# Row maxima moved within SBUF, the first batch's inputs alone before its scores, and the last batch's expert rows summed on TensorE

## The edit

The turned maxima go from `mT` straight to the operand's rows by SyncE's queue, in place of two transfers by GpSimd's queue by way of `scr_m` in DRAM. The first steps' `scores_q` are part of the plan, from unit -10, and the inputs of batches 1 to 3 are spread over units -8 to 36. For the last batch the expert rows stay in SBUF: x is put into a PSUM bank by a product with the identity (`hold_x`), and for each expert four products with a matrix of zeros and ones (`take`, `rejoin`) add its 80 rows to the tokens that they belong to; `finish` copies the bank.

```diff
-LEAD = 2
-TURN_AT = 0
+LEAD = 10
+TURN_LEAD = 5
@@ SyncE (max_turn and max_rows by GpSimd's queue are gone, m_out too)
+            def max_rows(L, s):
+                b, g = divmod(s, NG)
+                sp.wait_ge(m_copied, L * STEPS + s + 1)
+                for par in range(2):
+                    row = par * HALF + MAX_ROW
+                    sp.dma_start(qop[row:row + 3, b % 2, 2 * g:2 * g + 2,:].rearrange("p j (i q) -> p (j i) q", i=NI),
+                                 mT[24 * par:24 * (par + 1), s % 2,:]).then_inc(m_in[g], 16)
@@ TensorE
+            def hold_x():
+                pe.wait_ge(x_done, RESIDUAL[1, 0, LAST] + 1)
+                pe.wait_ge(pv_copied, LAYERS * STEPS)
+                mm(pvb[:], ident[:], x[:, LAST * NI:,:].rearrange("p i c -> p (i c)"), start=True, stop=False)
+            def rejoin(e):
+                n = SENT * NE + e
+                pe.wait_ge(takes_ready, e + 1)
+                pe.wait_ge(y_ready, y_ops(n + 1))
+                for i in range(NI):
+                    last = mm(pvb[:, i * C:(i + 1) * C], takes[:, e, i * P:(i + 1) * P], y_rows[n % Y_BUFFERS][:, 0:C],
+                              start=False, stop=(e == NE - 1 and i == NI - 1))
+                last.then_inc(rejoined, 1)
@@ VectorE, expert_turn
+                if g == SENT:
+                    V.scalar_tensor_tensor(out=y_rows[n % Y_BUFFERS][:, 0:C], in0=u[0:CAPACITY, 0, 0:C],
+                                           scalar=slot_w[:, e, LAST:LAST + 1], in1=gates[0:CAPACITY, B + LAST, 1,:],
+                                           op0=ALU.mult, op1=ALU.mult).then_inc(y_ready, 1)
+                    return
@@ VectorE
+            def take(e):
+                v.wait_ge(last_slots, 2)
+                V.tensor_scalar(takes[:, e,:], iota_t, home_f[:, e:e + 1], None, ALU.is_equal).then_inc(takes_ready, 1)
             def finish(b):
                 xb = x[:, tiles_of(b),:]
+                if b == LAST:
+                    v.wait_ge(rejoined, NE)
+                    v.wait_ge(x_done, RESIDUAL[1, 1, b])
+                    V.tensor_copy(xb.rearrange("p i c -> p (i c)"), pvb[:]).then_inc(x_done, 1)
+                    return
@@ attention_plan
     for gs in range(LAYERS * STEPS):
-        if gs >= LEAD:
-            for u in range(UNITS):
-                put(when(gs) - UNITS * LEAD + u, "scores_q", *divmod(gs, STEPS), u)
+        for u in range(UNITS):
+            put(when(gs) - LEAD + u, "scores_q", *divmod(gs, STEPS), u)
...
-    for gs in range(LEAD - 1, LAYERS * STEPS):
-        turned = when(gs) - UNITS * (LEAD - 1) + TURN_AT
-        put(turned, "max_turn", *divmod(gs, STEPS))
-        put(turned + 1, "max_rows", *divmod(gs, STEPS))
+    for gs in range(LAYERS * STEPS):
+        put(when(gs) - TURN_LEAD, "max_turn", *divmod(gs, STEPS))
+        put(when(gs) - TURN_LEAD, "max_rows", *divmod(gs, STEPS))
@@ order
-    first = []
-    for s in range(LEAD):
-        first += [("scores_q", 0, s, k) for k in range(UNITS)]
-        if s < LEAD - 1:
-            first += [("max_turn", 0, s), ("max_rows", 0, s)]
-    out += [("modulation", 1)] + with_extras(first, two[3:] + [("operands", 0, 1, g) for g in range(NG)] +
-                                             [("tokens",)] + [stage for both in zip(n[2], n[3]) for stage in both if stage != SPACE])
-    spread(more, 0, 13, input_stages(0, 2))
+    out += [("modulation", 1)]
+    spread(more, 2 - LEAD, 6, two[3:] + [("operands", 0, 1, g) for g in range(NG)])
+    spread(more, 4, 7, [("tokens",)] + [stage for both in zip(n[2], n[3]) for stage in both if stage != SPACE])
+    spread(more, 7, 18, input_stages(0, 2))
...
-    spread(more, 20, 35, input_stages(0, 3))
+    spread(more, 23, 36, input_stages(0, 3))
...
+    def kept(e):
+        return [("expert_turn", SENT, e), ("take", e)]
...
+    for e in range(NE + 2):
+        out += (hidden(SENT * NE + e + 1) if e + 1 < NE else []) + (outputs(SENT * NE + e) if e < NE else []) + \
+            (kept(e - 1) if 0 < e <= NE else []) + ([("rejoin", e - 2)] if e > 1 else [])
+        if e == NE:
+            out += [("bring", g) for g in range(SENT)] + [stage for b in range(LAST) for stage in (("finish", b), ("store", b))]
+    out += [("finish", LAST), ("store", LAST)]
```

More of the change, by code:

```diff
@@ L58 @@
 Y_BUFFERS = 4
+SENT = len(GROUPS) - 1
+LAST = B - 1
 REST = NE - 1
@@ L231, in build @@
         token_rows = nc.dram_tensor("token_rows", (2 * B * T, C), F32, kind="Internal").ap()
-        scr_m = nc.dram_tensor("scr_m", (B, NG, 48, P), BF16, kind="Internal").ap()
         ld_x = [sem(f"ld_x{b}") for b in range(B)]
@@ L254, in build @@
         reduced, msplit, m_copied = sem("reduced"), sem("msplit"), sem("m_copied")
-        m_out, m_in = [sem(f"m_out{g}") for g in range(NG)], [sem(f"m_in{g}") for g in range(NG)]
+        m_in = [sem(f"m_in{g}") for g in range(NG)]
         weights, pv_done, pv_copied = sem("weights"), sem("pv_done"), sem("pv_copied")
@@ L270, in build @@
         hidden1, yT_ready, y_ready = sem("hidden1"), sem("yT_ready"), sem("y_ready")
+        last_slots, takes_ready, rejoined = sem("last_slots"), sem("takes_ready"), sem("rejoined")
         homed = [sem(f"homed{k}") for k in range(Y_BUFFERS)]
@@ L292, in homes, with y_ops @@
             return sum(16 * len(GROUPS[m // NE]) for m in range(n % Y_BUFFERS, n + 1, Y_BUFFERS))
+        def y_ops(n):
+            return 2 * min(n, SENT * NE) + max(n - SENT * NE, 0)
         starts = {name: sum(n for _, n, _ in PACKS["rest"][:k]) for k, (name, _, _) in enumerate(PACKS["rest"])}
@@ L312, in weights_of @@
             return both[:, 0:FC[0] * P], both[:, FC[0] * P:2 * FC[0] * P].rearrange("p (k n) -> p k n", k=FC[0])
+        takes = pw[0:CAPACITY, 0:NE,:]
+        iota_t = pw[0:CAPACITY, NE,:]
         y_rows = [t[0:CAPACITY, k,:] for t in (full, rot) for k in range(2)]
@@ L468, in bring @@
             def bring(g):
+                assert g < SENT
                 for n in range(g * NE + NE - Y_BUFFERS, (g + 1) * NE):
@@ L479, in store @@
                 sp.dma_start(ov[b], x[:, b * NI:(b + 1) * NI,:]).then_inc(stored, 16)
-            work = dict(split_part=split_part, operands=operands, load_rest=load_rest, load_moe=load_moe,
+            work = dict(max_rows=max_rows, split_part=split_part, operands=operands, load_rest=load_rest, load_moe=load_moe,
                         rest_table_rows=rest_table_rows, blank_rows=blank_rows,
@@ L562, in expert_home @@
                 pool.wait_ge(slot_w_ready, GROUPS[g][-1] + 1)
-                pool.wait_ge(y_ready, 2 * (n + 1))
+                pool.wait_ge(y_ready, y_ops(n + 1))
                 for nth, b in enumerate(GROUPS[g]):
@@ L581, in lat @@
                 nc.gpsimd.tensor_tensor(lrstd[:], lve[:], negh[:], ALU.pow).then_inc(lat_rstd, 1)
[L583 to L598, removed]
             def split_part(L, b, n, k):
@@ L611, in split_part @@
                         .then_inc(split[n], 1)
-            work = dict(far_rows=far_rows, clear=clear, stat=stat, lat=lat, max_turn=max_turn, split_part=split_part,
-                        max_rows=max_rows, scatter0=scatter0, gather0=gather0, scatter=scatter,
+            work = dict(far_rows=far_rows, clear=clear, stat=stat, lat=lat, split_part=split_part,
+                        scatter0=scatter0, gather0=gather0, scatter=scatter,
                         expert_home=expert_home)
@@ L695, in max_turn @@
                     gp = gs - 2
-                    act.wait_ge(m_out[gp % NG], 16 * (gp // NG + 1))
+                    act.wait_ge(m_in[gp % NG], 32 * (gp // NG + 1))
                 nc.scalar.activation(mT[:, s % 2,:], src[0:48,:].bitcast(BF16)[:, 0:P], ACT.Copy)\
@@ L1121, in expert_turn @@
                 n = g * NE + e
-                u = next_pair(y_ready, 2 * n + 1)
+                u = next_pair(y_ready, y_ops(n) + 1)
                 pe.wait_ge(yT_ready, n + 1)
@@ L1133, in _ @@
                         dispatch0=dispatch0, hidden0=hidden0_of, outputs0=outputs0, tokens=tokens, dispatch=dispatch,
-                        expert_hidden=expert_hidden, expert_out=expert_out, expert_turn=expert_turn)
+                        expert_hidden=expert_hidden, expert_out=expert_out, expert_turn=expert_turn, hold_x=hold_x, rejoin=rejoin)
             for name, *at in ORDER:
@@ L1545, in expert_turn @@
                 if n >= Y_BUFFERS:
-                    v.wait_ge(homed[n % Y_BUFFERS], homes(n - Y_BUFFERS))
+                    before_it = n - Y_BUFFERS
+                    if before_it < SENT * NE:
+                        v.wait_ge(homed[n % Y_BUFFERS], homes(before_it))
+                    else:
+                        v.wait_ge(rejoined, before_it - SENT * NE + 1)
+                if g == SENT:
[3 more added lines that the diff above has]
+                    return
                 bs = slice(GROUPS[g][0], GROUPS[g][-1] + 1)
@@ L1552, in expert_turn, with token_row, last_tokens @@
```

(46 more changed lines are left out.)

## The computation

```python
for L in range(2):
    sa, ca, ga, sb, cb, gb = modulation(silu(c[L]) @ wmod[L])
    h = layernorm(x) * (1 + ca) + sa
    x = x + ga * attention[L](h)        # L0: latent keys and rope; L1: low-rank updates of the weights
    h = layernorm(x) * (1 + cb) + sb
    x = x + gb * experts[L](h)          # top 2 of 8: relu(h W1 + b1) W2 + b2, times the router's weight
# attention: softmax over keys 0..q of q k / sqrt(8), in float32
# experts[1]: each expert takes at most 512 / 8 * 1.25 = 80 tokens of a batch; the rest add nothing
```

## The kernel as it stood

| what | value |
|---|---|
| time, median of 3 | 670.09 us |
| the profiled execution, its time and span | 671.1 us, 668.9 us |
| TensorE, matmuls busy | 516.6 us (77%) |
| VectorE, ScalarE, GpSimd busy | 408.7, 320.0, 228.4 us |
| mean granted TensorE clock | 0.827 |
| share of the chain that ended last: TensorE, VectorE, DMA, GpSimd | 44%, 18%, 17%, 7% |
| in that chain: scr_m<-mT, qop<-scr_m | 7%, 5% |

### Its profile

How to read it: one execution, slowest core, us unless ns; L and a number is a source line. 1 busy time by engine, 2 the same in 40 slices (tenths; PEclk the granted TensorE clock), 3 DMA queues, 4 the chain that set the end, 5 groups by cost and what they waited for, 6 DMA issues and landing times.

```text
span 668.9 us, 14974 instructions
## 1 busy us (share of the span) xinstructions
PE 516.6 (77%) x5665; PEld 332.2 (50%) x5665; DVE 408.7 (61%) x1158; ACT 320.0 (48%) x690; POOL 228.4 (34%) x291
## 2 busy tenths in 40 slices
PE   3775996878879997975687589967868878589991
PEld 2443554334446654653564256633434344268891
DVE  4677785687777676435966465687677762231314
ACT  1211564445467675750376357644545646235540
POOL 5003220112431365054235421154521621407752
PEclk9655798888799998995899789987898997779755
DMA  7464246773731442177235622662241100501133
GB/s 210 109 173 134 65 127 175 180 173 95 231 124 47 110 122 72 55 203 210 67 103 163 188 66 64 170 173 72 56 122 52 45 3 10 148 8 42 41 118 103
DMA packets 86983, 74.04 MB, mean 111 GB/s; under 512 B 10176, under 2 KB 79219, under 8 KB 86900
## 3 DMA queue, kind: packets, MB, share of 16 engines
q1 hardware_dynamic: 79744, 65.65, 35.4%
q0 software_dynamic: 7168, 7.44, 4.0%
HBM read 45.86 MB, written 30.79 MB: 115 GB/s over the span
## 4 chain that ended last, share of the span: by engine, by line
PE 44%; DVE 18%; DMA 17%; issue 8%; POOL 7%; ACT 4%; SPq 1%; POOLq 0%; DVEq 0%; ACTq 0%
PE pvb L983 8%; DMA scr_m<-mT 7%; DMA qop<-scr_m 5%; PE bank L1108 4%; PE bank L1116 4%; PE bank L959 4%; PE pair L1081 3%; PE bank L1070 3%; PE pair L930 3%; DMA kop<-scr_k 2%; PE pair L993 2%; DVE routed L1223 2%; POOL slot_rows L526 2%; PE bank L855 2%; DVE negmax L1307 2%
## 5 line engine op out<-in xcount | busy, mean ns | idle before, releaser
L687 ACT ACTIVATE pw<-bank 128x512 f32<-128x512 f32 x320 | 173.9, 598 | 103.6 <-PE bank L965 100.5
L983 PE MATMUL pvb<-pw,vaug 128*32 128x512 f32 (+3 forms) x1024 | 110.1, 507 | 3.1 <-ACT oT L709 2.7
L959 PE MATMUL bank<-qop,kop 55*128 55x384 bf16 (+3 forms) x512 | 74.6, 324 | 44.6 <-DMA qop<-scr_m 35.4
L1307 DVE TENSOR_REDUCE negmax<-pair 128x2 f32<-128x1024 f32 x64 | 78.2, 1222 | 46.5 <-PE pair L936 46.5
L930 PE MATMUL pair<-kop,qop 55*128 55x384 bf16 (+3 forms) x512 | 77.1, 335 | 33.1 <-DMA kop<-scr_k 20.4
L1309 DVE TENSOR_REDUCE negmax<-pair 128x2 f32<-128x768 f32 x64 | 61.3, 957 | 35.2 <-PE pair L936 33.9
L959 PEld LDWEIGHTS bank<-qop,kop 55*128 55x128 bf16 x512 | 25.8, 95 | 83.6 <-DMA qop<-scr_m 37.8
L588 POOL DMA_DIRECT2D scr_m<-mT x32 | 19.1, 598 | 127.9 <-ACT mT L697 127.9
L597 POOL DMA_DIRECT2D qop<-scr_m x64 | 34.1, 538 | 80.7 <-DMA scr_m<-mT 80.7
L936 PEld LDWEIGHTS pair<-bits,wide 64*128 64x128 bf16 x1024 | 49.2, 104 | 18.0 <-issue 8.5
L965 PEld LDWEIGHTS bank<-bits,wide 64*128 64x128 bf16 x1024 | 47.7, 101 | 15.5 <-issue 5.4
(11 more groups left out here) (219 smaller groups left out, 993.1 us busy)
## 6 DMA issues: line engine op xcount, KB each, us to landing
shared<-rest_rows SPq DMA_DIRECT2D x28, 321.0 KB
qop<-scr_q SPq DMA_DIRECT2D x64, 102.0 KB
scr_q<-parts SPq DMA_DIRECT2D x48, 128.0 KB, 2.9
scr_k<-parts SPq DMA_DIRECT2D x48, 128.0 KB, 2.4
kop<-scr_k SPq DMA_DIRECT2D x64, 96.0 KB
token_rows<-blank SPq DMA_DIRECT2D x1, 2048.0 KB
arrived<-slot_rows SPq DMA_DIRECT2D x4, 512.0 KB, 6.3
y_rows<-latent SPq DMA_DIRECT2D x16, 128.0 KB, 2.0
```

Source lines behind the costliest of these rows:

```text
L687: nc.scalar.activation(pw[:, (s % 2) * ST_UNITS + 2 * k + v,:], src[:], ACT.Exp, scale=SCALE)\
L959: mm(dst[v][:, c0:c0 + n], kop[rows, b % 2, 2 * g + pr, j * P:(j + 1) * P], qop[rows, b % 2, 2 * g + pr, j * P:T], start=True, stop=False)
L983: last = mm(pvb[32 * h:32 * h + 32, j * P:T], vaug[:, b * NI + j, col:col + 32], pw[:, (s % 2) * ST_UNITS + slot, c0:c0 + T - j * P], star ...
L1307: V.tensor_reduce(nm[:,:, pr, 3], u[:], AX, ALU.max, negate=True).then_inc(reduced, 1)
```

## Expected

TensorE was taken to set the pace in attention, with the maxima's transfer as the wait ending last. The sum was 670 - 28 (maxima) - 7 (inputs) + 2 (tail) = 637 us, 618 to 656 in 8 of 10 cases.

## Measured

Change in run time: +1.0%.

The change made the kernel slower by about 1%: 676.16 us (median of 20 runs, 671.02 to 683.72) against 668.96 us for the kernel before beside it (median of 20, 662.93 to 674.9). The ratio is 1.0102, with a 95% interval of 1.0074 to 1.013. The forecast was 637 us.

The account below looks back on a forecast made before the run.

Parts of the forecast that it names:

- 28 us back from the maxima: In attention, ahead of the second scores: one transfer within SBUF instead of two through DRAM saves a landing, about 28 us.
- The way to slower that was named: SyncE's order: On SyncE's in-order queue the maxima wait behind bulk transfers and semaphores: 1.5 us more per step, about 690 us; slower 0.05.
- Waits for operands grow: In attention, the rest of the maxima's 35.4 us turns into waits for operands, which already hold 20.4 us.
- 7 us from the inputs spread over attention units: Between 42 and 156 us, moving other batches' inputs behind the first attention units overlaps the halves: 7 us more gained.
- 2 us lost in the tail: At the kernel's end: 5.6 us saved, 0/1 products add 9 us at clock 0.53, half at full; net some 2 lost.

## Review

### Why the prediction was wrong

The main cause of the outcome: the maxima were put on SyncE's queue, which issues in program order and also carries the operands, the experts' table rows, fetches, blank rows and weights. At five of the 32 steps the finished maxima waited 8 to 15 us for their issue, and TensorE waited 6.4 to 11.1 us for them. With the same transfers issued by GpSimd's queue and the rest of the change as it is, that wait fell from 47.4 to 2.0 us and the kernel took 635.6 us, 0.9548 (0.9484 to 0.9612) of the time before, where the change as made took 1.0102 (1.0074 to 1.013).

Step by step:

- **28 us back from the maxima.** This step failed. The prediction took one landing less per trip as time won by TensorE, and priced the transfer by where it goes, within SBUF, but not by what stands ahead of it on the queue that issues it. TensorE's wait for the maxima grew from 35.4 to 47.4 us. On GpSimd's queue the sign was right and the size too large: the kernel with all of the change but the maxima took 656.0 us, the one with the maxima within SBUF by GpSimd's queue 635.6 us, 20 us less. (Their traces show attention ending 28.5 us apart, at 574.2 and 545.7 us, but they are of the longest execution of the one and the shortest of the other.) On SyncE's queue the sign turned: against the same kernel attention ends 18.3 us later (592.5 us).
- **The way to slower that was named: SyncE's order.** It was the right mechanism, with a chance of 0.05 that was far too small, and in the wrong form. It was priced as 1.5 us more at each step, which over 32 steps would be 48 us and does not give the 690 us named for it. What happened is nothing at most steps and 6 to 11 us at five of them, where a run of other transfers was issued just ahead.
- **Waits for operands grow.** They were to take up the rest of the 35.4 us that TensorE waited for the maxima. They did not grow: 20.2 us after, 20.4 before.
- **7 us from the inputs spread over attention units.** The term was what is left of TensorE's 27 idle us between 42 and 156 us, after 20 for the maxima. That working was wrong: the trace before has 10.2 us of waits for the maxima there, in 3 waits (the 11.6 us of weight loads, with which it comes near 20, are the same waits seen again). In the kernel with all but the maxima, the sums of the sixth attention step are copied at 150.9 us instead of 162.7, so an early gain is there, even 11.8 us. By the ninth step it has shrunk to 4.4 us (194.7 and 199.2 us) and by the last to 0.4 us. Plan and tail together are worth some 11 us (ratio 0.9829); how that divides was not settled.
- **2 us lost in the tail.** With the last batch's sums on TensorE alone, the kernel before took 0.997 of its time (0.992 to 1.0021): 2 us gained, with an interval from 5 us gained to 1 us lost. The forecast is 4 us from that, but its terms were not right. After the last product 7.7 us remain, where 8.9 were counted and 14.5 stood before; and the clock over the last experts, taken as 0.53 or full, was 1.00 in all four traces that have the new tail, and 0.55 and 0.56 in the two that have the old one, so that in the trace of the change the eight experts with 32 products more took 23 us instead of 28.9.

With the maxima on GpSimd's queue the kernel's 635.6 us lie close to the forecast of 637, but that is partly luck: the maxima gave 20 us where 28 were counted, the rest some 11 where 5 were.

The Trainium skill's page "DMA: Bandwidth & Descriptors", in the section "Issuing engines are not separate DMA queues", says that transfers started by different engines run on the same 16 DMA engines, and that spreading them over issuing engines saves only the sequencer's time of issuing, usually small. Here the time before the issue was most of the cost, and not small: the maxima stood ready for 8 to 15 us, and moving two transfers of 6 KB per step from one issuing engine to another took the kernel from 676 to 636 us. The measurement decides. The same page of the Trainium skill, in "Queues, rings and completion order", says that each queue row has a ring of its own on each DMA engine, whose descriptors are consumed in ring order, and that a DMA engine takes turns between the rows it has work for. The traces fit this, but do not show it: with the maxima issued by GpSimd the packets of queue q0 rise from 3840 to 5888, so they travel by another queue, and a transfer takes 1.9 us to landing in the median, where from issue to use it took 5.1 to 6.9 us at the five late steps on SyncE's queue.

### What to carry to other kernels

Before a short transfer on the critical path is moved to another queue, list what that queue issues just ahead of it at every step, with bytes and semaphore waits: in-order issue makes the latest of them its start time. Taking the maxima off the queue of the bulk transfers was worth more here (676 to 636 us) than saving the trip through DRAM (656 to 636 us). When several parts of a change are made at once, a slower sum may hide a part that is worth keeping: three of the four kernels with parts of this change were not slower than the kernel before, and the best was 4.5% faster.

### What the runs showed of the hardware

- An issue on SyncE's queue is not a fixed cost. In the kernel after, the same kind of operand transfer (102 KB) took 0.25 us to issue at 178.37 us and 9.87 us at 181.26 us, right behind 2 MB of blank rows. The three other kernels that issue it right behind these rows show 9.04, 9.36 and 9.49 us.
- The last stage ran at a clock of 1.00 with the new tail and fell to 0.50 (1.2 GHz) with the old one. In the trace before, TensorE was busy 1.42 of 2.00 us and 1.59 of 2.00 us in the two stretches ahead of the fall, and all of the time afterwards, while the clock stayed at 0.50. With the new tail alone on that kernel it was busy 2.00 of 2.00 us at the same place, and the clock stayed at 1.00 (the last row):

```profile
624.00:626.00 2.00, 1.42 (x14) 1.16 (x12) 1.16 (x4) 1.28 (x3) 1.39 (x3) 1.00 0.15 41
626.00:628.00 2.00, 1.59 (x12) 1.50 (x12) 0.96 (x7) 1.35 (x5) 1.70 (x2) 1.00 0.07 19
628.00:630.00 2.00, 2.00 (x12) 1.94 (x11) 0.00 (x0) 1.22 (x5) 1.39 (x3) 0.62 0.19 48
630.00:634.00 4.00, 4.00 (x21) 3.95 (x20) 1.11 (x2) 1.64 (x5) 3.08 (x4) 0.50 0.13 33
```
```profile
626.00:628.00 2.00, 2.00 (x18) 1.45 (x16) 1.49 (x5) 1.59 (x3) 1.69 (x2) 1.00 0.15 40
```

That the short idle time made the clock fall was not tried, and one trace speaks against it as the whole cause: with all of the change but the maxima, TensorE was busy 3.07 of 4.00 us between 642 and 646 us, and the clock was 1.00 there and in the 5.6 us up to the last product.
